# Graph attention: three softmax parts on ScalarE at other steps, the correction's factor as a part of its own on VectorE

**Profile.** One profiled execution on the slowest core, in us unless ns is written; L12 is line 12 of the kernel. 1 busy time (PEld: TensorE's weight loads), 2 busy tenths in 40 slices (PEclk: granted clock), 3 DMA queues, 4 the chain that ended last, 5 costly groups with the idle time before them and its releaser, 6 DMA issues. The chain is left out here.

```text
span 6549.0 us, 83147 instructions
## 1 busy us (share of the span) xinstructions
PE 4479.6 (68%) x16388; PEld 3012.2 (46%) x16389; DVE 3943.3 (60%) x13248; ACT 2282.8 (35%) x7991; POOL 3610.3 (55%) x3642
## 2 busy tenths in 40 slices
PE   2477777655555676996557777775366666678798
PEld 2355555444444464664324444443244444434566
DVE  9655566455555564334467777777478788765110
ACT  1233333100000022221157777775345455533222
POOL 0477777357777722221567777753777777600232
PEclk5688888777777787998767777776667776788899
DMA  3333333233333332323554444432544444432221
GB/s 133 108 110 110 111 111 111 74 104 104 104 103 103 103 101 90 80 68 87 160 157 117 115 115 117 115 97 65 116 127 129 129 128 128 113 121 76 64 34 27
DMA packets 409516, 681.61 MB, mean 104 GB/s; under 512 B 88120, under 2 KB 292388, under 8 KB 407665
## 3 DMA queue, kind: packets, MB, share of 16 engines
q0 software_dynamic: 181552, 458.16, 26.8%
q1 hardware_dynamic: 213536, 213.17, 10.4%
q10 hardware_dynamic: 14112, 6.90, 0.5%
HBM read 557.34 MB, written 108.96 MB: 102 GB/s over the span
## 5 line engine op out<-in xcount | busy, mean ns | idle before, releaser
L2043 POOL DMA_INDIRECT gat_rows<-table,src_idx x1664 | 1648.0, 990 | 598.2 <-issue 446.4
L157 POOL DMA_INDIRECT conv_rows<-table,tile_src x1568 | 1500.6, 957 | 813.3 <-issue 469.4
L2106 PE MATMUL gat_bank<-gat_rows,gat_hot 128*128 128x264 f32 (+1 forms) x3328 | 1319.0, 536 | 554.1 <-DVE acc L1975 378.2
L191 PE MATMUL conv_part<-conv_rows,conv_hot 128*128 x3328 | 1090.5, 496 | 695.6 <-POOLq L150 630.7
L191 PEld LDWEIGHTS conv_part<-conv_rows,conv_hot 128*128 128x128 f32 x3328 | 820.7, 255 | 974.0 <-issue 817.7
L228 DVE TENSOR_TENSOR acc<-acc,conv_part 128x256 f32 x1664 | 701.4, 421 | 843.9 <-PE conv_part L191 719.7
L2106 PEld LDWEIGHTS gat_bank<-gat_rows,gat_hot 128*128 128x128 f32 x3328 | 759.7, 256 | 896.4 <-DVE acc L1975 575.2
L2150 ACT ACTIVATE gat_rows<-gat_rows 128x64 f32<-128x64 f32 (+1 forms) x4160 | 1164.4, 366 | 0.1
L1975 DVE TENSOR_TENSOR acc<-acc,gat_bank 128x264 f32 (+1 forms) x1664 | 703.1, 423 | 370.9 <-PE gat_bank L2106 216.6
L215 DVE TENSOR_SCALAR conv_hot<-iota,lane,weight 128x128 f32<-128x128 f32 x1664 | 448.0, 358 | 5.7 <-PEq L91 5.7
L1413 ACT ACTIVATE mid_xt<-mid_pt 128x512 f32<-128x512 f32 x49 | 29.1, 596 | 1089.6 <-PE mid_pt L1250 1089.4
(11 more groups left out here) (560 smaller groups left out, 5950.1 us busy)
## 6 DMA issues: line engine op xcount, KB each, us to landing
gat_rows<-table,src_idx POOLq DMA_INDIRECT x1664
conv_rows<-table,tile_src POOLq DMA_INDIRECT x1568, 2.8
experts_w<-in_L_ffn_w SPq DMA_DIRECT2D x16, 1024.0 KB
table<-acc SPq DMA_DIRECT2D x14, 896.0 KB, 8.3
xn_rows<-xn SPq DMA_DIRECT2D x14, 896.0 KB, 4.2
gat_rec<-record SPq DMA_DIRECT2D x52, 160.2 KB
experts_x<-slots SPq DMA_DIRECT2D x8, 1032.0 KB
slots<-prep_zeros SPq DMA_DIRECT2D x8, 1024.0 KB
```

Of the source, the lines that this page charges most:

```text
L157: nc.gpsimd.indirect_dma_start(out=rows[:, t % RINGT, :], out_offset=None, in_=table, in_offset=bass.IndirectOffsetOnAxis(ap=k.tile_src[:, ...
L191: nc.tensor.matmul(part[j % BANKS][:, 0:D], hot[:, h, j, :], rows[:, bass.ds(slots[j], 1), :].rearrange("p a d -> p (a d)"), start=True, s ...
L2043: nc.gpsimd.indirect_dma_start(out=rows[:, s % SLOTS, :], out_offset=None, in_=table, in_offset=bass.IndirectOffsetOnAxis(ap=k.src_idx[:, ...
L2106: nc.tensor.matmul(bank[s % BANKS][:, 0:ROW], hot[:, s // G % 2, s % G, :], rows[:, s % SLOTS, :], start=True, stop=True).then_inc(multipl ...
```

**Old kernel.**

- time, median of 3 runs: 6550.4 us (6547.23 to 6562.23)
- time of the profiled execution: 6550.68 us
- its span: 6549.0 us
- granted TensorE clock, mean: 0.785 of full speed
- PE, DVE, ACT, POOL busy: 4479.6, 3943.3, 2282.8, 3610.3 us
- attention with 4 heads: first and last gather begin: 3229.5 and 4390.3 us
- attention with 1 head: first and last gather begin: 4634.1 and 5708.1 us

**Computes.**

```python
h = (x @ W).reshape(n, H, C)
es = jnp.einsum('nhc,hc->nh', h, a_src)[src]
ed = jnp.einsum('nhc,hc->nh', h, a_dst)[dst]
e = jax.nn.leaky_relu(es + ed, negative_slope=0.2)
m = jax.ops.segment_max(e, dst, num_segments=n)
p = jnp.exp(e - m[dst])
z = jax.ops.segment_sum(p, dst, num_segments=n)
alpha = p / z[dst]
out = jax.ops.segment_sum(h[src] * alpha[:, :, None], dst, num_segments=n)
```

**Change tried.** On ACT, the part `keep` moves from behind step -11 to behind step -6, `exponentiate` from -9 to -7, and `place` from -5 to -3; `keep` now comes after `exponentiate`. On DVE, the subtraction of 1 from the factor is taken out of `shift_scores` (step -12) and becomes `take_loss`, behind step -5. TensorE's order is as it was: `turn_es` -18, `turn_strip` -13, `turn_columns` -10, `turn_p` -7.

```diff
@@ -1943,9 +1943,10 @@
                         dve.wait_ge(p_turned, c)
                     nc.vector.tensor_tensor(pq[:, :, :], r[:, 0:2 * P].rearrange("p (t e) -> p t e", t=2),
                                             shift[:, :].unsqueeze(1).to_broadcast([PP, 2, P]), ALU.subtract).then_inc(shifted, 1)
-                    if c:
-                        dve.wait_ge(kept_done, c)
-                        nc.vector.tensor_scalar(loss[:, c % 2, :], kept_share[:, :], -1.0, None, ALU.add).then_inc(loss_done, 1)
+
+                def take_loss(c):
+                    dve.wait_ge(kept_done, c)
+                    nc.vector.tensor_scalar(loss[:, c % 2, :], kept_share[:, :], -1.0, None, ALU.add).then_inc(loss_done, 1)
@@ -1983,7 +1984,7 @@
                 def softmax(s):
-                    for offset, part in ((-18, local_maxima), (-15, across_steps), (-12, shift_scores)):
+                    for offset, part in ((-18, local_maxima), (-15, across_steps), (-12, shift_scores), (-5, take_loss)):
@@ -2136,7 +2137,7 @@
                 def softmax(s):
-                    for offset, part in ((-11, keep), (-9, exponentiate), (-5, place)):
+                    for offset, part in ((-7, exponentiate), (-6, keep), (-3, place)):
```

**Forecast.** The prediction took DVE's waits for TensorE, behind ACT's scaled rows, to bound the four-head attention, and POOL's gathers the one-head. It summed 6550 - 50 = 6500 us, between 6468 and 6537 eight times in ten.

**Effect.** The edit saved 1.0% of the run time.

The changed kernel takes 6487.65 us (median of 4 runs, 6478.48 to 6490.79) beside 6553.48 us (median of 4) for the kernel before on the same chips: a ratio of 0.9896, with a 95% interval of 0.9879 to 0.9913, so 57 to 79 us less. The profiled execution has a span of 6486.2 us at a mean granted clock of 0.811.

| stretch (us) | before | after | difference |
|---|---|---|---|
| up to the first product, 4 heads | 3334.1 | 3335.2 | +1.1 |
| first to last product, 4 heads | 1128.2 | 1058.9 | -69.3 |
| last product to the first gather of the 1-head attention | 171.8 | 171.6 | -0.2 |
| first gather to last product, 1 head | 1113.0 | 1118.6 | +5.6 |
| from there to the end | 801.9 | 801.9 | 0.0 |

A forecast was written before the change was run, and what follows sets the result against it.

The forecast's parts named there:

- The main cause: Four-head attention: after the exponential ACT has six steps left instead of eight; 1.76 us a chunk, 90 us in all.
- the stop: Four-head attention: ACT no longer stands 4.63 us a chunk for the factor, but still waits for DVE's shift.
- The ceiling: Four-head attention: DVE can gain only its idle time waiting for TensorE, less its usual gaps, 71 us.
- This last step of the sum: Four-head attention: about 50 of the 71 us taken, as TensorE's matmuls and the later placing keep some waits.
- The one-head attention: One-head attention: POOL's 832 gathers run one behind the other, so the gain is about 0 to 3 us.
- The rival: Four-head attention: ACT without lead at step -7 delays turned probabilities and next chunk; 50 us slower, 6600 us; slower: 0.04.

**Why the prediction was right, and where its sum was short.**

**The main cause holds.** The kernel became 66 us faster because ScalarE (ACT) has less left to do behind its last wait in a chunk. Behind DVE's shift ACT still had to scale the rest of the chunk before the next one could begin, and the change leaves it six steps there instead of eight. The forecast priced this at two steps of 0.98 us less 0.20 us for the factor, 1.76 us a chunk. Measured, ACT's stretch from the exponential to the chunk's last row fell from 8.12 to 6.30 us (1.82), and the time from shift to the next chunk's start from 11.15 to 9.35 us (1.80). The pieces around ACT's stretch did not change: 0.45 us from shift to exponential, and 2.59 us from the last row to the next chunk's start. In one chunk of the kernel before ACT was busy in 10.71 of 11.16 us behind the shift. The factor itself costs ACT 0.11 us there and not 0.20, and the two steps 1.93 us: with the exponential alone moved the stretch took 6.19 us.

**Both of ACT's large moves are needed, and the one with the big wait is not the one that pays.** The factor's 4.63 us stop was the largest wait on ACT, 233 us over the stage. With the factor's parts moved alone the kernel took 6557.69 us, 0.2% more than before: ACT stood 5.6 us a chunk for the shift instead. With the exponential moved alone it took 6501.7 us, 0.7% less, with the stop for the factor still there. The whole change gives 1.0%, since the exponential then starts as soon as the shift is there and not 1.1 us later. The forecast named the stop, but put no price on it, since ACT "still has to wait for DVE's shift"; the runs bear that out. It did not say that the exponential's move alone would bring most of the gain. Moving `place` brought nothing: with it put back the kernel took 6482.59 us. The Trainium skill, PSUM — Partial Sum Buffer, section Engine vs sequencer instructions, says that the queues of ScalarE, VectorE and GpSimd are strict FIFO; the traces agree, as ACT's scaling of later rows stood behind the wait for the factor (4.63 us) before and behind the wait for the shift (4.06 us) after.

**The ceiling held too, but I took too little of it.** The forecast had 90 us over the 51 chunks on ACT's side. It cut them to 71 us, since DVE can gain no more than its own idle time, and then to about 50, for waits that "TensorE's matmuls and the later placing" would keep. This last step of the sum failed: the attention with four heads became 69.3 us shorter, all but the whole ceiling. DVE's waits for TensorE fell from 128.0 us to 30.5 us, of which all but some 4 us are the pauses of 0.21 us that it makes in any case. Its idle time in this attention as a whole fell from 258.5 to 186.1 us. The placing cost nothing, and TensorE's matmuls got faster instead of keeping waits: its mean matmul of this stage between 3400 and 4200 us went from 544 to 511 ns, as its granted clock rose from 0.74 to 0.81. The 1.80 us were not kept whole, as the ceiling had it: the half of the chunk in front of the shift grew from 10.80 to 11.27 us, because DVE now leaves the other half with work left over. Its last addition of a chunk begins 0.21 us behind the next chunk's start on TensorE, and began 0.25 us before it. Four more operations on DVE (0.83 us a chunk) show the same: the kernel before took them without loss (6545.3 us, ratio 0.9999), the changed one paid 24.5 us in this attention (6494.75 us in all, ratio 0.9922 where it had been 0.9896).

**The one-head attention went the other way.** The forecast had 0 to 3 us of gain there, from the gathers that follow one on another. They do set the pace, but the stage became 5.6 us longer, and the gathers themselves account for it: 817.9 us of busy time for 832 of them instead of 812.3. The forecast took their time as given. These are one profiled execution of each kernel, and the whole times of the changed kernel alone spread over 12 us, so whether the change caused the 5.6 us is not shown. That is why the sum (69.3 less 5.6, and 1 us in front) ends at 63 and not at 70 us less in the profiled executions; the medians differ by 66 us, where the forecast had 50.

**The rival did not come.** It would have been 50 us slower, had ACT been without a lead at step -7, so that the turn of the probabilities on TensorE waited for it. TensorE turns the probabilities 0.57 us after the exponential begins, where it was 2.67 us before, and ACT stands 4.2 us idle at that step: the lead is more than what the move takes.

**What to carry to other kernels.**

In an engine's fixed order, count what it still has to do behind the last thing it must wait for: as long as this engine times that stretch, work moved in front of the wait is free and work left behind it is paid. Here two steps of scaling, priced at 1.96 us, gave back 1.93. A small part that is moved behind it costs too (0.11 us). The size of a wait does not tell its worth; if the next wait on the same engine is for a later result of the same partner, taking the first away only moves it. The gain then has its bound in the idle time of the engine that closes the loop, less the pauses it makes anyway, and here it was all but reached (69.3 of 71 us).

**What the runs showed of the hardware.**

- TensorE's clock followed the order of the other engines. With four heads (3400 to 4200 us) it is granted 0.74 before and 0.81 after, 0.74 with three of ACT's four scalings of a step left out, and 0.81 with the exponential moved alone, though all have the same products. Both kernels stop TensorE for DVE in the middle of the chunk, 2.73 us before and 3.06 us after in the chunks read, and around that stop the clock falls to 0.50, its lower level of 1.2 GHz. What differs is how long it stays there: some 10 or 14 us a time before, some 7 us in most chunks and 10 in the others after, so that it is mostly back at full clock for the half behind the shift (0.93 in the chunk shown, 0.73 before). Why it comes back sooner is open.
- The slow half shows in the time only where TensorE and not ACT is what DVE waits for. With three of four scalings left out, the stretch from DVE's shift to the next chunk's start took 8.9 us where its mean clock was 0.73 and 10.5 us where it was 0.62. In the kernel before and in the changed one it held at 11.15 to 11.22 and at 9.33 to 9.40 us, though the low stretches differ from chunk to chunk, and ACT's chain accounts for all of it. So no share of the clock shows in the 1.80 us won there; over the 69 us of the attention it was not separated by a run.
- Nearly all slow gathers lie beside operations of DVE. The median is 946 ns, the slowest 1994 ns with four heads and 1680 with one. In the changed kernel all 45 gathers over 1.1 us in the four-head attention from 3350 to 4400 us overlap one-hot operations, and with one head 43 of 61 do. Most that overlap them are not slowed: 179 of 760 and 188 of 832 gathers overlap them in all. One of the slow ones and its neighbour on DVE:

```profile
3888.30 1.66 DVE L1953 TENSOR_SCALAR gat_hot<-iota,lane 128x128 f32<-128x128 f32 x8
3888.67 1.99 POOL L2044 DMA_INDIRECT gat_rows<-table,src_idx  x1 [0.30 <-issue]
```

  It takes more than the operation alone: in the two kernels with four more one-hot operations a chunk (0.83 us in a row instead of 1.66), 156 gathers overlap only the added ones, and none of them took over 1.10 us.

  With one head, where the gathers set the pace, the span from the first gather to the last product moved between 1108 and 1123 us over the runs, with the time above 0.945 us that the gathers took: 26.1 us before (1113.0), 31.7 after (1118.6), 36.5 with the exponential alone moved (1123.0), 21.2 in the changed kernel with four more operations on DVE a chunk (1108.1). So the gathers account for the 10.5 us by which that last stage was shorter. That their overlap with DVE is the cause, and that such differences come from the order and not from one execution to the next, was read from one profiled execution of each and not tested by a run. The Trainium skill, SBUF — State Buffer, section SBUF: two separate sides, says that a DMA issued by GpSimd has its descriptors held up while VectorE runs an operation in a two-port mode. The traces agree in so far as slow gathers lie beside the one-hot operations, with 1.99 us beside 0.95; in which mode those run, no trace shows.
